# Second linear layer made token-major from x1, with the identity in its weights and the score layer joined to it

**Profiler page.** One profiled execution on the slowest core, in us unless ns is written; L12 is line 12 of the kernel. 1 busy time (PEld: TensorE's weight loads), 2 busy tenths in 40 slices (PEclk: granted clock), 3 DMA queues, 4 the chain that ended last, 5 costly groups with the idle time before them and its releaser, 6 DMA issues.

```text
span 101.8 us, 1998 instructions
## 1 busy us (share of the span) xinstructions
PE 85.2 (84%) x468; PEld 69.9 (69%) x468; DVE 79.3 (78%) x317; ACT 37.5 (37%) x111; POOL 36.9 (36%) x58
## 2 busy tenths in 40 slices
PE   4939929999999999989996999899879747986940
PEld 3627629986877889878875898787668624864620
DVE  0003745449799999999999999999999899498980
ACT  0500342304531456247504763455346523901400
POOL 7220010000240030773193309713921392288570
PEclk9999995569999999999999999999999999999998
DMA  2583443352623764088606850884356018602014
GB/s 47 119 302 100 103 103 103 103 181 77 170 59 94 221 226 121 0 232 267 184 19 238 245 168 12 282 255 125 92 177 195 0 77 241 177 21 110 0 52 155
DMA packets 7642, 13.88 MB, mean 136 GB/s; under 512 B 1106, under 2 KB 1746, under 8 KB 7634
## 3 DMA queue, kind: packets, MB, share of 16 engines
q1 hardware_dynamic: 6048, 11.56, 37.7%
q10 hardware_dynamic: 1586, 2.23, 7.0%
HBM read 11.69 MB, written 2.10 MB: 135 GB/s over the span
## 4 chain that ended last, share of the span: by engine, by line
DVE 38%; PE 33%; SPq 10%; issue 9%; DMA 3%; POOL 2%; ACT 1%; POOLq 1%; DVEq 1%
SPq L286 8%; DVE x_fm L653 6%; PE ps_du L459 5%; PE ps_t L402 5%; DVE x3bu L669 4%; DVE dkey L603 4%; PE ps_pl L437 4%; PE ps_l L383 3%; DVE x_fm L661 3%; DVE nmasked L609 3%; PE ps_x L393 3%; DMA w_third<-w_dram 3%; DVE y_tm L677 2%; DVE nbmax_o L600 2%; PE ps_x L469 2%
## 5 line engine op out<-in xcount | busy, mean ns | idle before, releaser
L1010 POOL TENSOR_TENSOR scaled<-n_tm,rows_sb 128x512 f32<-128x512 f32 x6 | 7.6, 1271 | 19.9 <-ACT n_tm L894 19.9
L383 PE MATMUL ps_l<-x_fm,w_sb 128*128 128x256 f32 x44 | 11.4, 383 | 1.8 <-DMA w_sb<-w_dram 1.7
L459 PE MATMUL ps_du<-x_fm,w_sb 128*128 128x256 f32 x32 | 9.1, 404 | 4.2 <-DVE x_fm L661 4.2
L568 DVE SCALAR_TENSOR_TENSOR x_fm<-ps_l,w_sb,x_fm 128x256 f32<-128x256 f32 x11 | 5.2, 475 | 8.3 <-PE ps_l L383 8.3
L997 POOL TENSOR_TENSOR rstd<-veps,half_neg 128x2 f32<-128x2 f32 x8 | 5.8, 724 | 15.6 <-DVE veps L695 15.5
L991 POOL COPY mask_b<-masks 128x132 f32 x8 | 2.4, 296 | 21.9 <-DVE nmax L609 18.3
L383 PEld LDWEIGHTS ps_l<-x_fm,w_sb 128*128 128x128 f32 x44 | 7.9, 190 | 3.5 <-issue 2.7
L448 PE MATMUL ps_pl<-x_fm,w_sb 128*128 128x256 f32 x32 | 9.7, 386 | 0.1
L1004 POOL TENSOR_TENSOR x3b<-x_tm,rows_sb 128x512 f32<-128x512 f32 x7 | 8.9, 1272 | 2.0 <-ACT x_tm L887 2.0
L448 PE MATMUL ps_x<-x_fm,w_sb 128*128 128x256 f32 x32 | 9.5, 379 | 0.0
L459 PEld LDWEIGHTS ps_du<-x_fm,w_sb 128*128 128x128 f32 x32 | 5.2, 188 | 5.8 <-issue 3.4
(11 more groups left out here) (111 smaller groups left out, 206.0 us busy)
## 6 DMA issues: line engine op xcount, KB each, us to landing
w_sb<-w_dram SPq DMA_DIRECT2D x15, 257.0 KB, 3.1
rows_sb<-rows_dram SPq DMA_DIRECT2D x7, 384.0 KB, 3.7
w_sb<-w_dram SPq DMA_DIRECT2D x8, 256.5 KB, 3.0
x_fm<-xT_dram ACTq DMA_DIRECT2D x7, 256.0 KB, 3.4
out_dram<-out_tm SPq DMA_DIRECT2D x6, 256.0 KB, 3.3
out_dram<-out_tm SPq DMA_DIRECT2D x4, 128.0 KB, 1.8
rows_last<-rows_dram SPq DMA_DIRECT2D x1, 384.0 KB, 4.6
w_third<-w_dram SPq DMA_DIRECT2D x1, 257.0 KB, 2.6
```

Source lines behind the costliest of these rows:

```text
L383: mm = nc.tensor.matmul(banks[m], w0b[:, k * DIM + m * P:k * DIM + (m + 1) * P], x0[:, k, :], start=(k == 0), stop=(k == CH - 1))
L459: mm = nc.tensor.matmul(down, w3_sb[p][:, k * BOT:(k + 1) * BOT], x3_fm[p][:, k, :], start=(k == 0), stop=(k == CH - 1))
L1010: nc.gpsimd.tensor_tensor(scaled[p][:, :, :], n_tm[p][:, :, :], row_of(rows_sb[p], G), ALU.mult).then_inc(scaled_ready, 1)
```

**Old kernel.**

| | before |
|---|---|
| time, median of 3 runs (lowest, highest) | 102.07 us (100.86, 103.28) |
| span of the profiled execution | 101.8 us |
| PE / DVE busy | 85.2 us (84%) / 79.3 us (78%) |
| ACT / POOL busy | 37.5 us (37%) / 36.9 us (36%) |
| DMA | 13.88 MB, mean 136 GB/s |
| chain that ended last, largest shares | DVE 38%, PE 33%, SP's queue 10% |

**Task.**

```python
x1 = x + x @ W0[i0] + b0[i0]
s  = tanh(x1 @ W1 + b1) @ v                                  # one score per token
p  = softmax(where(mask[i1][j, l], s[l], -1e30), axis=l)     # prefix, postfix or all but l == j
x2 = x1 + (p @ x1) / count(mask[i1], axis=l)
x3 = x2 + x2 @ W2[i2].T + b2[i2]
y  = x3 + relu(x3 @ Wd[i3] + bd[i3]) @ Wu[i3] + bu[i3]
out = x3 + layernorm(y) * g[i3] + b[i3]
```

**Patch.** With W' = W2.T + I, x3 = (x1 + pooled) W' + b2. Since pooling works on tokens and W' on features, x3 = P (x1 W') + b2, where P holds the softmax weights over the count, and the identity. So x1 W' is made token-major from x1 before pooling, in one product with the score layer, whose W1 lies beside W2 in each weight row; GpSimd adds the identity into the weights after they land. Pooling gives x3 itself. The transposes of x1, x2 and the separate x3 are gone. `bu` is put into x3 ahead, its share of the down projection is taken out of the bias (an extra column of x3), and the up projection adds onto the transposed x3 in PSUM; y's statistics and normalisation read it there. The subtraction of maxima moved into ScalarE's activations (bias operands). Weights and inputs have a buffer for every batch, loads are issued without waiting for one, the batches are written out with three of them in the steps of TensorE and VectorE (GpSimd and the stores trail), and g and b - bu are broadcast from a small table that is put back to DRAM.

```diff
-            def x1_to_tm(X):
-            def score_layer(X):
-            def l2(X, banks):
-                for k in range(CH):
-                    pe.wait_ge(x2fm_ready, TB * CH * b + TB * (k + 1))
-                    for m in range(CH):
-                        mm = nc.tensor.matmul(banks[m], w2_sb[p][:, k * DIM + m * P:k * DIM + (m + 1) * P],
-                                              x2_fm[p][:, k, :], start=(k == 0), stop=(k == CH - 1))
+            def token_block(b, s):
+                if s == 0:
+                    pe.wait_ge(w2_ready, all_of(b))
+                    pe.wait_ge(x1_ready, all_of(b, CH))
+                    if b > 0:
+                        pe.wait_ge(vtm_ready, all_of(b - 1))
+                for k in range(CH):
+                    mm = nc.tensor.matmul(ps_v[:, s * 512:s * 512 + V_COLS], x1_fm[b][:, k, s * P:(s + 1) * P],
+                                          wt_sb[b][:, k * V_COLS:(k + 1) * V_COLS], start=(k == 0), stop=(k == CH - 1))
+                mm.then_inc(v_done, 1)
...
+            for b in range(BATCHES + 2):            # PE, A/B/C: batch b, b - 1, b - 2
+                if A: token_block(b, 0)
+                if C: pool(b - 2)
+                if A: token_block(b, 1)
+                if C: adapter_down(b - 2)
+                if B: key_sum_rows(b - 1)
+                if C: x3_to_tm(b - 2)
+                if b + 1 < BATCHES: l0(b + 1)
+                if C: adapter_up(b - 2)
+                if A: score_rows(b)
+                if B: transpose_probs(b - 1)
...
-            def up_residual(X):
-            def y_block(X, s, banks=ps_up):
-            def x2_half(X, m, banks=ps_pool):
+            def x3_half(b, m):
...
+                for j in range(TB):
+                    nc.vector.tensor_scalar(spread[b][:, m, j * P:(j + 1) * P], pw_t[b][:, TB + j, 0:P], pooled[m][:, 1 - j, P:P + 1],
+                                            shift[b][:, m:m + 1], ALU.mult, ALU.add).then_inc(spread_ready, 1)
...
+                nc.vector.tensor_tensor(x3_fm[b][:, m, 0:SEQ].rearrange("p (j n) -> p j n", j=TB), pooled[m][:, :, 0:P],
+                                        spread[b][:, m, :].rearrange("p (j n) -> p j n", j=TB), ALU.add).then_inc(x3fm_ready, 1)
...
+            for b in range(BATCHES + 2):            # DVE
+                if A: score_bias(b)
+                if C: bottleneck_bias(b - 2)
+                if A: score_sums(b)
+                if B: row_sums(b - 1); normalise_probs(b - 1)
+                if b + 1 < BATCHES: x1(b + 1)
+                if C: y_stats(b - 2); y_mean_var(b - 2)
+                if A: block_maxima(b); row_maxima(b, 0)
+                if 0 <= b - 2 < LAST: y_shift(b - 2)
+                if A: row_maxima(b, 1)
+                if B: x3_half(b - 1, 0); x3_half(b - 1, 1)
...
+            def add_identity(b):                    # POOL
+                pool.wait_ge(w2_in[b], 16)
+                blocks = wt_sb[b][:, 0:CH * DIAG].rearrange("p (k n) -> p k n", k=CH)[:, :, 0:P]
+                nc.gpsimd.tensor_tensor(blocks, blocks, ident[:, :].rearrange("p (o n) -> p o n", o=1).to_broadcast([P, CH, P]),
+                                        ALU.add).then_inc(w2_ready, 1)
```

More of the change, by code:

```diff
@@ L37 @@
 AX = mybir.AxisListType
+SP_ENGINE = (mybir.EngineType.SP,)
+POOL_ENGINE = (mybir.EngineType.Pool,)
 P = 128
@@ L45 @@
 NTYPES = 3
+NPROFILES = 8
 ROW = CH * DIM
 W0_COLS = ROW + CH
[L48 to L51, removed]
+V_COLS = DIM + ATT
+B2 = CH * V_COLS
+W2_COLS = B2 + CH
+WD = W2_COLS
+WU = WD + CH * BOT
+BD = WU + DIM
+BU = BD + 1
+W3_COLS = CH * BOT + DIM + 1 + CH
+WT_COLS = W2_COLS + W3_COLS
+DIAG = V_COLS + P
 MASK_COLS = P + 2 * TB
+FLAG, RCOUNT = P, P + TB
 MASKED = 1e30
@@ L55, with build @@
 WARMUP = 4
-STAGES = 4
-LOOP_FROM, LOOP_TO = 3, 7
-def build(nc, xT, w0, w1, b1, v, w2, w3, rows, ids, out):
+LAST = BATCHES - 1
+def build(nc, xT, w0, b1, v, w2, w3, rows, ids, out):
     with ExitStack() as ctx:
@@ L63, in sb, with each, bank @@
             return ctx.enter_context(nc.sbuf_tensor(name, shape, dt))
[L65 to L69, removed]
+        def each(name, shape, n=BATCHES):
+            made = [sb(f"{name}{i}", shape) for i in range(n)]
+            return [made[b % n] for b in range(BATCHES)]
+        def bank(name, n=1):
+            return ctx.enter_context(nc.psum_tensor(name, [P, 512 * n], F32))
         def sem(name):
@@ L134, in build @@
-        out_tm = pair("out_tm", [P, TB, DIM])
+        table = sb("table", [NPROFILES, 3 * DIM])
+        table_dram = nc.dram_tensor("table_dram", (NPROFILES, 2 * DIM), F32, kind="Internal").ap()
+        x0_fm = each("x0_fm", [P, CH, SEQ])
+        w0_sb = each("w0_sb", [P, W0_COLS])
+        wt_sb = each("wt_sb", [P, WT_COLS])
+        gc_sb = each("gc_sb", [P, 2 * DIM])
+        mask_b = each("mask_b", [P, MASK_COLS])
+        x1_fm = each("x1_fm", [P, CH, SEQ], 2)
+        v_tm = each("v_tm", [P, TB, DIM], 3)
@@ new lines, in build @@
+        pre = each("pre", [P, TB, ATT], 2)
+        attv = each("attv", [P, TB, ATT], 2)
+        nscore = each("nscore", [P, TB])
+        nbmax = each("nbmax", [P, TB])
+        nbmax_o = each("nbmax_o", [P, TB])
+        nmasked = each("nmasked", [P, TB, P], 2)
+        nmax = each("nmax", [P, TB])
+        prob = each("prob", [P, TB, P], 2)
+        psum_row = each("psum_row", [P, TB])
+        wother = each("wother", [P, TB])
+        rowsum = each("rowsum", [P, TB])
+        rsum = each("rsum", [P, TB])
@@ new lines, in build @@
+        rdenom = each("rdenom", [P, TB])
+        wother_n = each("wother_n", [P, TB])
+        prob_n = each("prob_n", [P, TB, P], 2)
+        pw_t = each("pw_t", [P, 2 * TB, P + 4], 3)
+        shift = each("shift", [P, CH])
+        spread = each("spread", [P, CH, SEQ], 2)
+        x3_fm = each("x3_fm", [P, CH, SEQ + 1], 3)
+        zbias = each("zbias", [P, 1])
+        z_fm = each("z_fm", [P, SEQ], 2)
+        x3_tm = each("x3_tm", [P, TB, DIM], 2)
+        x3c = each("x3c", [P, TB, DIM], 2)
@@ L135, in build @@
+        stats = each("stats", [P, TB, 6])
+        meanvar = each("meanvar", [P, TB, 2])
+        veps = each("veps", [P, TB])
+        rstd = each("rstd", [P, TB])
+        nmean = each("nmean", [P, TB])
+        n_tm = each("n_tm", [P, TB, DIM], 2)
+        scaled = each("scaled", [P, TB, DIM], 2)
+        out_tm = each("out_tm", [P, TB, DIM], 3)
         centred = sb("centred", [P, TB, DIM])
+        out_last = sb("out_last", [P, TB, DIM])
         ps_l0 = bank("ps_l0")
-        ps_x1 = bank("ps_x1")
@@ L166, in build @@
[L166 to L174, removed]
+        ps_v = bank("ps_v", 2)
+        ps_sd = bank("ps_sd")
@@ new lines, in build @@
+        ps_t = bank("ps_t")
+        ps_p = [bank("ps_p0"), bank("ps_p1")]
+        ps_y = bank("ps_y")
+        l0_half = [ps_l0[:, m * SEQ:(m + 1) * SEQ] for m in range(CH)]
+        v_blocks = ps_v[:, :].rearrange("p (s n) -> p s n", s=TB)
+        att = v_blocks[:, :, V_COLS:V_COLS + ATT]
+        scores = ps_sd[:, 0:SEQ]
+        down = ps_sd[:, 0:SEQ + 1]
+        pooled = [x[:, 0:TB * (P + 1)].rearrange("p (j n) -> p j n", j=TB) for x in ps_p]
+        key_sums = ps_p[0][:, TB * (P + 1):TB * (P + 1) + TB]
@@ L176, in build @@
+        ids_in = sem("ids_in")
+        b1_in = sem("b1_in")
+        v_in = sem("v_in")
+        rows_in = sem("rows_in")
+        x0_in = [sem(f"x0_in{b}") for b in range(BATCHES)]
+        w0_in = [sem(f"w0_in{b}") for b in range(BATCHES)]
+        w2_in = [sem(f"w2_in{b}") for b in range(BATCHES)]
+        w3_in = [sem(f"w3_in{b}") for b in range(BATCHES)]
+        gc_in = [sem(f"gc_in{b}") for b in range(BATCHES)]
+        stored = [sem(f"stored{i}") for i in range(3)]
         gp_own = sem("gp_own")
@@ L252, in upto @@
[L252 to L275, removed]
-        HEAD = [batch(0, b) for b in range(3)]
-        TAIL = [batch(0, b) for b in range(BATCHES - 3, BATCHES)]
+        def all_of(b, per_batch=1):
+            return (b + 1) * per_batch
+        def rows_of(table, field, first, last, n, engine):
+            _, values = nc.values_load_multi_w_load_instructions(table[0:1, field * BATCHES + first:field * BATCHES + last],
+                                                                 engines=engine, min_val=0, max_val=n - 1)
+            return values
@@ new lines, in _ @@
+            load_w3(0, i3[0])
+            load_w2(2, i2[2])
+            load_w0(3, i0[2])
+            load_x(3)
+            load_w3(1, i3[1])
+            load_w2(3, i2[3])
+            sp.wait_ge(table_ready, 1)
+            sp.dma_start(table_dram[:, :], table[:, 0:2 * DIM]).then_inc(table_out, 16)
+            for b in range(4, BATCHES):
+                load_w0(b, i0[b - 1])
+                load_x(b)
+                load_w2(b, i2[b])
+                load_w3(b - 2, i3[b - 2])
+                if b == 4:
+                    sp.wait_ge(table_out, 16)
+                load_gc(b - 4, i3[b - 4])
@@ new lines, in _ @@
+            for b in (LAST - 1, LAST):
```

(223 more changed lines are left out.)

811 lines of the change are left out of this document (165 added, 646 removed).

**Forecast.** Prediction: TensorE and VectorE both bound the old steady stretch, TensorE alone the new one. 102.1 us less 7 for six full batches and 2.5 for both ends gives 92.6; predicted 92.5 us, 87 to 99 in 8 of 10 cases.

**Outcome.** New time over old: 1.0274, so slower.

| | before | after |
|---|---|---|
| time, median (lowest, highest) | 102.07 us (100.74, 103.28), 6 runs | 105.1 us (104.18, 110.2), 6 runs |
| ratio to before | | 1.0274, 95% interval 1.0161 to 1.0387 |
| profiled execution: time, span | span 101.8 us | 105.93 us, span 104.2 us |
| PE / DVE busy | 85.2 / 79.3 us | 77.0 / 68.7 us |
| ACT / POOL busy | 37.5 / 36.9 us | 40.9 / 49.5 us |

The kernel is 2.7% slower, where 9% faster was forecast. The ratio compares the executions with a high mean granted clock; three of the changed kernel's six have it (0.966, about 104.2 us), the other three (0.872 to 0.918, 105.9 to 110.2 us, the profiled one among them) are left out. TensorE and VectorE did lose work, 8.2 and 10.6 us, and little of it came off the time.

What follows compares the result with a forecast made beforehand.

Steps and rivals of the forecast that it cites:

- At the start nothing waits for a free buffer: Start and end of the kernel: no buffer waits and a shorter last batch were to save 2.5 us on both ends.
- Steps of 9.1 us instead of 10.3: Steady stretch: a batch was to fall from about 10.3 to 9.1 us, six full batches at 1.2 us giving 7 us.
- VectorE falls to 7.6 us a batch: VectorE, each batch: from 9.9 us, 2.4 us of operations go and a bias of about 0.2 comes, leaving about 7.6 us.
- `spread`, put at 0.35 us or shorter: VectorE: the four x2 operations of 0.35 us were to become four of the same size or shorter.
- GpSimd stays under its limit: GpSimd: busy 4.7 of 10 us before, it gains a weight addition and smaller operations without becoming a bound.
- TensorE becomes the only bound: Steady batch: TensorE needs about 8.5 us, plus 0.6 us for the down projection's wait on x3, giving 9.1 us.
- the joined products, put at 3.0 us: TensorE, each batch: as many products as the linear layer had, 320 columns wide instead of 256, estimated at 3.0 us.
- The strongest way to end slower: Single banks and stricter order add 2 us of waits per batch, identity delays the start: about 105 us; chance of slower 0.05.

**Why the prediction was wrong.**

The main cause of the slower time is the start. The token-major product joins the score layer to the second linear layer, so the first thing that a batch needs after x1 is no longer the small shared W1 but its own second-layer weights with the identity added. These are asked for at 10.2 us, are ready at 13.8, and TensorE, idle for 4.15 us, then runs the products with them at half clock (1.2 GHz): 4.63 us instead of the 2.4 that the next batch's take at full clock. The end of the first down projection came 5.4 us later than in the kernel before (32.0 against 26.6 us). With that load moved to the front, and the last steps kept at full clock in both kernels, the time went from 104.68 to 101.79 us, and the ratio to the kernel before from 1.0265 to 1.0001. Filling the wait with idle products alone, with the weights ready even 0.6 us later, brought the first down projection 1.8 us earlier, so half or more of the 3.6 us that the early load and the full clock behind it save there is clock. The kernel before ran at half clock at its start as well, from 15 to 22 us, but its longest wait behind the first layer was 1.94 us. The Trainium skill, "TensorE: Matmul & The Clock Gate", section "Part 1: The HAM clock gate", states that the array's clock follows how busy it has been and knows two levels; in the profiled executions here the granted clock, read in half microseconds, was 0.50 or 1.00 but for those in which it changed, so the traces agree on the two levels.

The forecast was 9.5 us faster, the profiled executions 2.4 us slower. Of the 11.9 us between, some 7.3 lie in the start and the end (4.8 longer instead of 2.5 shorter) and 4.7 in the steps (2.3 instead of 7). Point by point:

- *"At the start nothing waits for a free buffer"; 2.5 us off both ends together.* This step failed, and with the wrong sign. Free buffers are not what either kernel's start waits for: in the kernel before, too, the first seven loads of weights and rows are issued without such a wait, so nothing could be gained there. And the prediction put the new wait at nothing: it did not follow batch 0's first token-major product back to the load it needs. The kernel before asks for these weights at 9.31 us, hardly earlier than the changed kernel at 10.20, but first uses them at 22.99. The start became 5.4 us longer. The end became 0.6 us shorter, and 1.5 us with idle products that kept its clock full (24.5 us against 26.0).
- *Steps of 9.1 us instead of 10.3: 1.2 us each, 7 us in all.* The new step was nearly right (9.36 us), the old one was not: 9.82 us by the down projections of batches 0 and 5. Dividing VectorE's busy time by eight batches and its steady share put work of the start and the end into the step. The gain was 0.46 us a step and 2.3 us over five.
- *VectorE falls to 7.6 us a batch and is no bound any more.* It is busy 9.0 of 10 us, 8.4 us a step. `spread`, put at 0.35 us or shorter, takes 0.490 in the mean: the pair for the first half 0.54 us, the pair for the second 1.23, while GpSimd's `scaled` (the normalised y times g) runs; in batch 0, with GpSimd idle, the second pair took 0.53. `prob_n` went from 342 to 555 ns, with GpSimd's `x3c` (x3 with the last bias added) beside it. By these means the two cost 1.0 us a batch more than forecast, which covers the miss of 0.8. Reading the weights of `spread` in PSUM brought both pairs to 0.66 us, and in two of five steps `prob_n` then took 1.62 us for its pair instead of 1.00, for a reason not shown: the step fell to 9.11 us on average. The Trainium skill, "SBUF — State Buffer", section "Who interferes with whom", says that VectorE shares one pair of SBUF ports with GpSimd, and that a VectorE operation with two SBUF inputs, or in a mode that uses both ports (tensor_scalar can enter one), waits for a GpSimd operation that holds it or makes that wait; the numbers of `spread` agree.
- *GpSimd stays under its limit.* True of GpSimd itself (6.0 of 10 us instead of 4.7), but its operations, now smaller and more, cost VectorE time on the ring.
- *TensorE becomes the only bound, with 8.5 us a batch, and 0.6 us for the wait of the down projection on x3.* The share came out (8.93 of 10 us, 8.4 us a step), in part by luck, since the joined products, put at 3.0 us, take 2.4 at full clock. The wait was 1.07 us a step (0.15 and 0.92 before the two halves). The bound was not TensorE alone: a step is a ring of 3.1 us on TensorE and 6.2 on VectorE in turn. Moving the next batch's first layer ahead of the down projection took it off that ring, and the step fell only to 9.12 us, since the way from down to up projection was then uncovered. Neither that move nor the reading of `spread` in PSUM frees the step alone; both together were not tried.
- *The strongest way to end slower, about 105 us: waits of 2 us in every batch, and the identity holding up the start.* The time came out, in part by luck: the identity and its weights did hold up the start, the waits of 2 us in every batch did not come, and they were to make up most of the loss.

The end hid the cause for a while. With the early load alone the first down projection came 3.4 us earlier and the time stayed at 105.66 us: the last two steps, in which only one or two batches are left, ran at half clock from 77.2 to 90.9 us and took 27.9 instead of 24.5 us. Small idle products in TensorE's waits there brought 101.79 us. So the time saved at the start had been given back by the clock at the end. In the changed kernel as it is, the same idle products do not show in the ratio (1.0265 against 1.0274).

Open: why the half clock at the end came in some executions and not in others with the same last steps, and the 1.8 us by which the start, with the early load, still trails the kernel before (28.4 against 26.6 us). Two things are seen there, neither tried: batch 1's second-layer weights are the next to come late (ready at 17.2 to 17.7 us, and TensorE stood 2.79 us for them with the early load alone), and in the execution with 28.4 us the first layer of batch 0 ran at half clock, 3.65 us where others took 1.97.

**What to carry to other kernels.**

When a change joins two layers, look which operand the first product of the first batch now needs, and when its load is issued; here half or more of what such a wait cost was TensorE's clock behind it. Measure a step between two like events in the steady stretch, not as busy time over the number of rounds. And look at the last steps of a pipeline for the granted clock before calling a gain at the start void: here they ran at half clock in some executions and gave the gain back.

**What the runs showed that was not expected.**

- TensorE's clock at the end decided some 3.4 us with the early load: the same last steps took 27.9 us with the clock at half for 13.7 us of them, and 24.5 us with two or three idle products of 128 columns in each gap.
- Reading a 128x128 operand of VectorE's tensor_scalar in PSUM costs a little when nothing interferes (0.66 us a pair instead of 0.54) and saves much when GpSimd is at work (0.66 instead of 1.23).
- Reading row numbers on SP one after another is slow: between the load of batch 0's first-layer weights at about 3 us and that of its second-layer weights at 10.2 us stand 15 of them and one other load.
